# An attention and mixture-of-experts layer on one core: a new stage order, q and k split into bf16 parts on VectorE, and expert tiles of 128 rows

## The diff under test

Every stage gets a new place in STAGES. The a uses of the PSUM bank lie one to a block, mostly, and the transposes left over from the preparation (carry_stack 4 to 15) lie between blocks 0 and 28; before, the first sequence had them three by three behind blocks 0 to 3 and the later ones had four of them there. The shared expert's steps hang on stages instead of blocks. The split of q and k, which GpSimd (k_parts) and VectorE (q_part) did, is done by VectorE alone in five steps for each half, q and k together. The expert tiles have 128 rows instead of 256, and there are 72 of them instead of 40; two more PSUM banks and buffers let the hidden layer of a tile run two tiles ahead, and one copy moves a tile's weights and biases. The bias line is stored 16 times per head instead of 128 times, and read back in 8 transfers instead of one.

```diff
 STAGES = [
-    (0, "carry_stack", 12), (1, "carry_stack", 13), (2, "carry_stack", 14), (3, "carry_stack", 15),
-    (2, "carry_v", 3),
-    (0, "x_square", 0), (3, "x_var", 0), (3, "x_norm", 0), (5, "x_t", 0), (6, "x_t", 1),
-    *[(7 + t, "qkv", t) for t in range(TILES)],
-    (12, "qk_square", 0), (13, "qk_ss", 0), (14, "qk_rs", 0), (15, "qk_rs", 1), (15, "qk_rs", 2),
-    (16, "qk_n", 0), (16, "k_parts", 0), (17, "q_part", 0), (18, "q_part", 1), (19, "q_part", 2),
-    (15, "qk_square", 1), (18, "qk_ss", 1), (19, "qk_rs", 3), (20, "qk_rs", 4), (21, "qk_rs", 5),
-    (22, "qk_n", 1), (22, "k_parts", 1), (23, "q_part", 3), (24, "q_part", 4), (25, "q_part", 5),
-    (17, "v_mean", 0),
-    (23, "v", 0), (28, "v", 1), (38, "v", 2),
-    *[(27 + i, "stack", i) for i in range(4)],
-    *[(32 + i, "stack", 4 + i) for i in range(4)],
-    *[(38 + i, "stack", 8 + i) for i in range(4)],
-    (3, "o_t", 0), (4, "o_t", 1), (5, "y", 0), (6, "y", 1),
-    (7, "y_square", 0), (8, "y_var", 0), (9, "y_norm", 0), (10, "y_t", 0), (11, "y_t", 1),
-    *[(12 + c, "h", c) for c in range(FC)],
-    *[(16 + t, "z", t) for t in range(CT)],
-    *[(20 + c, "h", FC + c) for c in range(FC)],
-    *[(24 + t, "z", CT + t) for t in range(CT)],
-    (28, "centre", 0), (29, "c_square", 0), (30, "c_var", 0), (31, "x1", 0),
-    (33, "x1_t", 0), (34, "x1_t", 1), (35, "logits", 0),
-    (36, "shift_logits", 0), (37, "route", 0), (38, "route", 1), (39, "rank", 0),
-    (40, "place", 0), (41, "gates_t", 0), (42, "gates_t", 1), (43, "b2", 0), (44, "b2", 1),
-    (43, "scatter", 0), (47, "stored", 0),
+    (0, "carry_stack", 4),
+    (2, "x_square", 0), (2, "carry_stack", 5),
+    (3, "o_t", 0),
+    (4, "carry_stack", 6), (4, "o_t", 1),
+    (5, "carry_v", 3),
+    (6, "carry_stack", 7), (6, "x_var", 0),
+    (7, "x_norm", 0), (7, "carry_stack", 8), (7, "y", 0),
+    (8, "y", 1), (8, "x_t", 0),
+    (9, "x_t", 1), (9, "y_square", 0),
+    (10, "qkv", 0),
+    (12, "carry_stack", 9), (12, "y_var", 0),
+    (13, "qkv", 1),
+    (14, "qkv", 2),
+    (15, "qkv", 3), (15, "y_norm", 0),
+    (16, "y_t", 0), (16, "qk_square", 0), (16, "carry_stack", 10),
+    (17, "qkv", 4), (17, "qk_ss", 0),
+    (18, "qkv", 5), (18, "qk_rs", 0), (18, "qk_rs", 1),
+    (19, "qkv", 6), (19, "qk_rs", 2), (19, "y_t", 1),
+    (20, "h", 0), (20, "qkv", 7),
+    (21, "h", 1),
+    (22, "qk_square", 1), (22, "h", 2), (22, "qk_ss", 1), (22, "carry_stack", 11),
+    (23, "h", 3), (23, "qk_n", 0),
+    (24, "z", 0), (24, "carry_stack", 12), (24, "z", 1),
+    (25, "carry_stack", 13), (25, "qk_rs", 3),
+    (26, "z", 2), (26, "carry_stack", 14),
+    (27, "qk_rs", 4), (27, "z", 3),
+    (28, "carry_stack", 15), (28, "h", 4), (28, "split", 0),
+    (29, "h", 5), (29, "split", 1), (29, "split", 2), (29, "split", 3), (29, "split", 4),
+    (30, "h", 6),
+    (31, "qk_rs", 5), (31, "h", 7),
+    (32, "qk_n", 1), (32, "split", 5), (32, "z", 4),
+    (33, "split", 6), (33, "z", 5), (33, "v", 0), (33, "z", 6),
+    (34, "split", 7), (34, "z", 7),
+    (35, "centre", 0),
+    (36, "c_square", 0), (36, "c_var", 0), (36, "v_mean", 0),
+    (37, "split", 8), (37, "x1", 0),
+    (38, "x1_t", 0),
+    (39, "x1_t", 1), (39, "split", 9),
+    (40, "logits", 0), (40, "shift_logits", 0), (40, "stack", 0), (40, "route", 0),
+    (42, "route", 1),
+    (43, "rank", 0), (43, "stack", 1), (43, "place", 0), (43, "gates_t", 0), (43, "place", 1),
+    (44, "stack", 2),
+    (45, "gates_t", 1),
+    (46, "v", 1), (46, "b2", 0), (46, "scatter", 0), (46, "stack", 3),
+    (47, "b2", 1), (47, "v", 2), (47, "stored", 0),
 ]
...
 NEWTON = 3
-SHARED_EARLY = [(2, "hidden", 0), (7, "out", 0), (8, "add", 0), (8, "hidden", 1), (28, "out", 1), (28, "add", 1),
-                (29, "hidden", 2), (31, "out", 2), (31, "add", 2), (37, "hidden", 3), (39, "out", 3), (40, "add", 3),
-                (40, "hidden", 4), (44, "out", 4), (44, "add", 4)]
-NEARLY = len(SHARED_EARLY) // 3
+PE_SHARED = {("y", 1): [("out", 0), ("hidden", 1)], ("z", 7): [("out", 1), ("hidden", 2), ("out", 2)],
+             ("logits", 0): [("hidden", 3)], ("rank", 0): [("out", 3), ("hidden", 4)], ("b2", 0): [("out", 4)]}
+ACT_SHARED = {("y", 1): 1, ("z", 7): 2, ("route", 0): 3, ("rank", 0): 4}
+DVE_SHARED = {("y_var", 0): 0, ("centre", 0): 1, ("c_var", 0): 2, ("place", 1): 3, ("b2", 1): 4}
+NEARLY = 5
...
+USES_A = [(s, n) for row in ORDER for s, n in row if s in ("x_t", "qkv", "v_mean", "stack", "carry_stack")]
+OWN_A = [u for u in USES_A if u[0] != "carry_stack"]
+CARRY_A = [u for u in USES_A if u[0] == "carry_stack"]
+NOWN, NBOTH = len(OWN_A), len(USES_A)
+def a_at(bb, name, n):
+    if name == "stack" and n in CARRIED:
+        if isinstance(bb, int) and bb == BATCH - 1:
+            return NOWN + NBOTH * bb + CARRY_A.index(("carry_stack", n))
+        return NOWN + NBOTH * bb + USES_A.index(("carry_stack", n))
+    if later(bb):
+        return NOWN + NBOTH * (bb - 1) + USES_A.index((name, n))
+    return OWN_A.index((name, n))
+ALL_A = NOWN + NBOTH * (BATCH - 1) + len(CARRY_A)
...
-SLOTS = 2 * P
+SLOTS = P
...
 XBUF = 8
 WBUF = 4
+WCOLS = HIDDEN + FC * E + FC
 ETILES = -(-((PICKS - EXPERTS) // SLOTS + EXPERTS) // XBUF) * XBUF
+HBUF = 4
+XTBUF = 4
...
         ps = ctx.enter_context(nc.psum_tensor("ps", [P, 8, 512], F32))
...
-            kt_mem[:, 2048:3072], kt_mem[:, 3072:4096], *[probs[:, FC + 2 * n:FC + 2 * n + 2].rearrange("p a n -> p (a n)") for n in range(2)])]
-        x_b1 = k_mem[:, 2592:2592 + WBUF * FC].rearrange("p (k c) -> p k c", k=WBUF)
-        x_h = k_mem[:, 0:2 * FC * SLOTS].rearrange("p (k c n) -> p k c n", k=2, c=FC)
-        x_xt = k_mem[:, 2048:2048 + 2 * SLOTS].rearrange("p (k n) -> p k n", k=2)
-        x_rows = qt_mem[:, 0:XBUF * 2 * 132].rearrange("p (k s r) -> p k s r", k=XBUF, s=2)
-        x_y = kt_mem[:, 0:XBUF * SLOTS].rearrange("p (k s d) -> p k s d", k=XBUF, s=2)
+        all_w = big.rearrange("p (e n) -> p e n", e=EXPERTS)
+        wide = probs[:].rearrange("p a n -> p (a n)")
+        x_w = [wide[:, FC * CHUNK:FC * CHUNK + WCOLS], kt_mem[:, 1024:1024 + WCOLS], kt_mem[:, 2052:2052 + WCOLS],
...
+            sp.dma_start(bias_line, line.unsqueeze(1).to_broadcast([HEADS, REPEATS, TOEP])).then_inc(line_stored, 16)
             sp.wait_ge(line_stored, 16)
-            skewed = bass.AP(bias_line.tensor, P - 1, [[TOEP - 1, P], [P * TOEP, HEADS], [1, NEAR]])
-            sp.dma_start(bias_near[:], skewed).then_inc(bias_loaded, 16)
+            for first in range(0, P, REPEATS):
+                skewed = bass.AP(bias_line.tensor, P - 1 - first, [[TOEP - 1, REPEATS], [REPEATS * TOEP, HEADS], [1, NEAR]])
+                sp.dma_start(bias_near[first:first + REPEATS], skewed).then_inc(bias_loaded, 16)
             sp.dma_start(rows[PAD_ROW0:ROWS, :], pad_rows[EXPERTS * SLOTS:, :]).then_inc(pads_stored, 16)
...
+            sp.wait_ge(a_full, ALL_A)
             sp.wait_ge(near_added, NNEAR * BATCH)
-            sp.dma_start(all_w2, moe_w2.rearrange("e p n -> p e n")).then_inc(xw_loaded, 16)
+            for dst, src in ((all_w[:, :, 0:HIDDEN], moe_w1), (all_w[:, :, HIDDEN:HIDDEN + FC * E], moe_w2),
+                             (all_w[:, :, HIDDEN + FC * E:WCOLS], moe_b1)):
+                sp.dma_start(dst, src.rearrange("e p n -> p e n")).then_inc(xw_loaded, 16)
             sp.wait_ge(planned, 1)
...
-                    last = nc.tensor.transpose(ps[:, 6 + k % 2, P * h:P * (h + 1)], x_rows[:, k, h, 0:E], id_f[:])
-                last.then_inc(xt_ps, 1)
+                nc.tensor.transpose(ps[:, 6 + k % 2, 0:SLOTS], x_rows[:, k, 0:E], id_f[:]).then_inc(xt_ps, 1)
             def expert_hidden(i, k):
                 pe.wait_ge(xw_copied, XBUF * i + k + 1)
                 pe.wait_ge(xt_copied, XBUF * i + k + 1)
                 for c in range(FC):
-                    mm = nc.tensor.matmul(ps[:, 2 * (k % 2) + c // 2, SLOTS * (c % 2):SLOTS * (c % 2 + 1)],
-                                          x_w[k % WBUF][:, 0, P * c:P * (c + 1)], x_xt[:, k % 2, :], start=True, stop=True)
-                    if c % 2:
-                        mm.then_inc(xh_ps, 1)
+                    last = nc.tensor.matmul(ps[:, k % HBUF, SLOTS * c:SLOTS * (c + 1)], x_w[k % WBUF][:, P * c:P * (c + 1)],
+                                            x_xt[:, k % XTBUF, :], start=True, stop=True)
+                last.then_inc(xh_ps, 1)
             def expert_out(i, k):
-                pe.wait_ge(xh_done, FC * (XBUF * i + k + 1))
+                pe.wait_ge(xh_done, XBUF * i + k + 1)
                 pe.wait_ge(xy_copied, XBUF * i + k + 1)
-                for h in range(2):
-                    for c in range(FC):
-                        last = nc.tensor.matmul(ps[:, 4 + k % 2, P * h:P * (h + 1)], x_h[:, k % 2, c, P * h:P * (h + 1)],
-                                                x_w[k % WBUF][:, 1, E * c:E * (c + 1)], start=(c == 0), stop=(c == FC - 1))
+                for c in range(FC):
```

(144 more changed lines are left out.)

115 lines of the change are left out of this document (56 added, 59 removed).

## What the kernel has to compute

```python
xn = rms_norm(x, ln1_w)
q, k, v = heads(xn @ Wq), heads(xn @ Wk), heads(xn @ Wv)
q, k = normalize_kq(q), normalize_kq(k)
attn = (einsum("bqhd,bkhd->bhqk", q, k) + rel_bias[bucket]) * scale
attn = softmax(where(k_pos < q_pos, attn, -1e6))
y = einsum("bhqk,bkhd->bqhd", attn, v) @ Wo + x
a = relu(rms_norm(y, ln2_w) @ W1) @ W2 + y
x = layernorm(x + a)
gates = top2(softmax(x @ w_router.T))
acc = gelu(x @ Ws1.T + bs1) @ Ws2.T + bs2
acc += sum_e gates[e] * (gelu(x @ W1[e].T + b1[e]) @ W2[e].T + b2[e])
out = layernorm(x + acc / sqrt(1.25))
```

## Baseline

| | us |
|---|---|
| median of 3 runs | 938.01 |
| profiled execution, its own time | 934.25 |
| its span | 932.4 |
| TensorE (PE) busy | 747.2 (80%) |
| VectorE (DVE) busy | 546.9 (59%) |
| ScalarE (ACT) busy | 509.6 (55%) |
| GpSimd (POOL) busy | 367.0 (39%) |
| first matmul of scores in the chain of waits | at 74.95 |
| stretch 70 to 140 us: PE busy, granted clock | 56.19 of 70, 0.74 |
| stretch 300 to 465 us (about one full round): PE busy, granted clock | 144.70 of 165, 0.90 |
| stretch 640 to 735 us (rest of the last sequence, shared expert): PE busy | 81.84 of 95 |
| stretch 735 to 885 us (experts): PE busy, granted clock | 149.36 of 150, 1.00 |
| end of the span after the last expert (885 to 932 us): PE busy | 0.32 of 47 |

### One profiled run, no edit

The page is one execution under the profiler, slowest core; times in us unless marked ns, Lnnn a source line. Parts: engine busy times, 40 slices in busy tenths (PEclk is TensorE's granted clock), DMA queues, the critical chain, the costliest instruction groups (busy, mean ns, idle before and its releaser), DMA issues.

```text
span 932.4 us, 16784 instructions
## 1 busy us (share of the span) xinstructions
PE 747.2 (80%) x5139; PEld 405.1 (43%) x5139; DVE 546.9 (59%) x1410; ACT 509.6 (55%) x1204; POOL 367.0 (39%) x276
## 2 busy tenths in 40 slices
PE   3406986898996988998899899998888899999900
PEld 2203321233341443433433333325566699999900
DVE  3773389656488775478866555654144144444445
ACT  1104764778855667784477787765243344444405
POOL 4471135310544416344543320325145055555554
PEclk9856787799998989998899999979999999999955
DMA  6960000000000001000000300003001322222172
GB/s 173 97 164 1 1 1 1 1 2 1 1 2 1 2 1 47 5 1 1 1 2 24 115 1 1 2 15 122 1 4 49 90 72 68 68 71 77 42 191 90
DMA packets 43298, 37.49 MB, mean 40 GB/s; under 512 B 6247, under 2 KB 38290, under 8 KB 43058
## 3 DMA queue, kind: packets, MB, share of 16 engines
q1 hardware_dynamic: 38214, 26.79, 12.3%
q0 software_dynamic: 4608, 9.51, 3.1%
q10 hardware_dynamic: 396, 0.22, 0.1%
HBM read 21.76 MB, written 16.88 MB: 41 GB/s over the span
## 4 chain that ended last, share of the span: by engine, by line
PE 52%; DVE 20%; ACT 10%; issue 8%; POOL 5%; DMA 2%; SPq 1%; DVEq 0%; ACTq 0%; POOLq 0%
PE ps L537 11%; PE ps L523 8%; PE ps L737 8%; PE ps L727 7%; ACT probs L813 7%; DVE ps L1190 5%; PE ps L580 3%; DVE qk_n L1135 2%; PE ps L609 2%; PE ps L615 2%; DVE q_mem L1129 2%; PE ps L547 2%; PE ps L563 2%; POOL rows L989 2%; PE ps L720 1%
## 5 line engine op out<-in xcount | busy, mean ns | idle before, releaser
L813 ACT ACTIVATE probs<-ps 128x512 f32<-128x512 f32 (+4 forms) x768 | 322.4, 509 | 120.5 <-DVE ps L1190 78.8
L1190 DVE TENSOR_TENSOR ps<-ps,bias_near 128x256 f32<-128x256 f32 (+1 forms) x576 | 183.5, 381 | 95.8 <-PE ps L523 91.5
L523 PE MATMUL ps<-qt_mem,kt_mem 64*128 64x512 bf16 (+3 forms) x768 | 164.6, 354 | 56.1 <-ACT probs L813 40.4
L537 PE MATMUL ps<-probs,v_one 128*9 128x512 f32 (+3 forms) x1536 | 177.3, 536 | 0.5 <-ACT probs L813 0.5
L523 PEld LDWEIGHTS ps<-qt_mem,kt_mem 64*128 64x128 bf16 x768 | 46.2, 94 | 186.2 <-ACT probs L813 158.2
L1022 POOL DMA_INDIRECT picked<-kt_mem,qt_mem x80 | 79.1, 989 | 93.1 <-DVE kt_mem L1410 79.5
L849 ACT ACTIVATE k_mem<-ps,k_mem 128x256 f32<-128x256 f32 x160 | 67.1, 470 | 86.7 <-PE ps L727 85.7
L989 POOL DMA_INDIRECT rows<-stage,idx x64 | 61.8, 966 | 79.2 <-DVE idx L1286 60.9
L884 POOL TENSOR_TENSOR k_mem<-qk_n,ones_f 128x1024 bf16<-128x1024 f32 (+1 forms) x24 | 61.0, 2542 | 65.4 <-DVE qk_n L1113 64.2
L1410 DVE TENSOR_SCALAR kt_mem<-ps,qt_mem 128x128 f32<-128x128 f32 x80 | 24.4, 347 | 71.2 <-PE ps L737 71.2
L776 ACT COPY qt_mem<-ps 128x1024 bf16<-128x1024 bf16 x32 | 32.6, 1018 | 55.6 <-PE ps L580 55.5
(11 more groups left out here) (192 smaller groups left out, 1193.5 us busy)
## 6 DMA issues: line engine op xcount, KB each, us to landing
qt_mem<-rows SPq DMA_DIRECT2D x40, 130.0 KB, 2.2
bias_line<-y SPq DMA_DIRECT2D x1, 3072.0 KB, 34.4
xs<-in_x SPq DMA_DIRECT2D x4, 512.0 KB, 6.5
bias_near<-bias_line SPq DMA_DIRECT2D x1, 2048.0 KB, 8.3
q_mem<-in_moe_w SPq DMA_DIRECT2D x1, 2048.0 KB, 8.4
bias_near<-in_moe_w SPq DMA_DIRECT2D x1, 2048.0 KB, 10.8
qt_mem<-picked SPq DMA_DIRECT2D x4, 512.0 KB, 7.0
kt_mem<-picked SPq DMA_DIRECT2D x4, 512.0 KB, 7.2
```

The lines of the kernel that those rows point to most:

```text
L523: nc.tensor.matmul(ps[:, BANK_SCORES + s % SCORE_SLOTS, lo:CHUNK], k_t[part, pair, P * j:P * (j + 1)], q_t[part, pair, CHUNK * qc + lo:CHU ...
L537: mm = nc.tensor.matmul(ps[32 * h:32 * h + HD + 1, BANK_O, lo:CHUNK], v_one[:, j, GROUP * g + h, :], probs[:, (GROUP * i + h) % PROB_SLOTS ...
L813: nc.scalar.activation(probs[:, slot, lo:CHUNK], ps[:, bank, lo:CHUNK], ACT.Exp).then_inc(exp_done, 1)
L1190: nc.vector.tensor_tensor(bank, bank, bias_near[:, head, off:off + hi - lo], ALU.add).then_inc(near_added, 1)
```

## Measured

Faster: a run takes 8.4% less time than it did.

The changed kernel takes 857.54 us (median of 4 runs, 855.77 to 863.85) against 936.88 us: a ratio of 0.916, with a 95% interval of 0.912 to 0.920. The profiled execution has a span of 856.6 us against 932.4. In the table a round runs from its first exponential to that of the next (the last round to its last exponential), the experts from the first matmul of a hidden layer to TensorE's last.

A forecast was written before the change was run, and what follows sets the result against it. TensorE was taken to bound the experts and, less tightly, the rounds, and a chain of short dependent steps the start; 938 less 10, 5, 6, 12 and 2 gave 903 us, forecast as 902, range 876 to 924.

The forecast's parts named there:

- First round of scores: First round: left-over transposes no longer three to a block with read-outs in the chain, 14 us of TensorE idle; saves 6 us.
- Other rounds: Three later rounds: shorter split steps and stages spread one to a block return TensorE idle time; 4 us each, 12 saved.
- Experts: Expert tiles: 128 rows take half of 3.73 us, about 1.87; 134 us against 149, saving 13, perhaps 10 with seams.
- Start: Ahead of the first scores: GpSimd's steps leave the chain, bias set-up now precedes TensorE's first transposes; net 5 us saved.
- The last stretch and the end: After the rounds and at the kernel's end: the reordered shared expert saves 2 us.
- The way to end slower: Rounds: dependent stages behind one block cause recurring 3 to 6 us waits, outweighing the experts' gain; 950 us, chance of slower 0.04.

## Afterwards

### Why the prediction was wrong

The direction was right and the size was not: 902 us was forecast, in a range from 876 to 924, and 857.54 was measured. The step that failed is the one that sized the rounds of scores by TensorE's idle time: it gave them 18 us (6 in the first, 12 in the others), and they became 71.9 us shorter (561.6 to 489.7).

The main cause of the outcome is the new places of the stages between the blocks of scores. With the old split of q and k put back in the new order, the rounds were still 49.9 us shorter than before; with the new split in both kernels, the order alone made 61.9. Two pieces of the order were undone alone. The twelve transposes of q and k that the preparation leaves over for the rounds, put back three to a block, made the first round 16.0 us longer, and only in that round had the kernel before had them so (in all four rounds it cost 57.3 us, 914.26 us in all). VectorE's chain for q and k (sum of squares, inverse root, normalisation, split), crowded into twelve blocks, made the rounds 28.7 us longer.

- **First round of scores, 6 us forecast, 35.2 measured.** The forecast took the 14 us of TensorE's idle time between 70 and 140 us as what there was to gain. But only 17 of the 35 us are idle time (26.1 to 9.2 us in the round), and 18 are busy time. Some of these 18 are eight groups of transposes that moved to the last round; others are matmuls at the upper clock level, with a granted clock of 0.93 instead of 0.81. The transposes in threes show the second part by itself: with the same number of matmuls the round was busy for 7.4 us more, at 0.86.
- **Other rounds, 12 us forecast for three, 36.7 measured** (17.4, 18.1 and 1.2). The forecast let 4 of TensorE's 20 idle us a round come back. In round 2 the idle time fell by 8.8 us (19.0 to 10.2) and the busy time by 9.2 (129.0 to 119.8), at a granted clock of 0.96 instead of 0.93. ScalarE's waits, at its exponentials, for VectorE to add the position bias to the scores fell from 78.8 to 42.8 us over the four rounds. The time went from the second quarter of rounds 2 and 3 above all (46.5 to 32.0 us in round 2), where VectorE had nearly its whole chain for q and k among these sums.
- **What stays open.** Spreading that chain in the old order moved time from one quarter to the next and gained nothing (560.2 us of rounds against 561.6 with the old split, 553.5 against 551.6 with the new). From the old order with the new split and the chain spread to the changed kernel there are 14.6 and 16.1 us in rounds 2 and 3, and 31.2 in round 1, of which the spacing of the transposes explains some 16. Part of the other 15 us in round 1 is the eight groups of transposes that moved to the last round. What else of the order makes some 15 us a round was not isolated. One rival was not tested: twelve of the sixteen feed-forward steps of the sequence before stood in the second quarter too, beside the chain, and now four do. It can act in rounds 2 and 3 only, as round 1 has no sequence before it.
- **Experts, 10 us in the sum, 6.6 measured.** The mechanism was right: TensorE bounds them, VectorE and ScalarE fit, and a tile takes 1.895 us against the 1.87 forecast. The forecast's own tile times (149 and 134 us) lie 15 us apart, and it allowed up to 5 for seams. The longer tile costs 2.4 and the seams and waits 6.
- **Start, 5 us forecast, 5.0 measured.** Two terms stand in it. The new split is worth 7.7 us (first exponential at 77.8 us with the old split, 70.1 with the new), as GpSimd's multiplications left the chain. The rest of the change costs 2.7 (77.8 against 75.1 before): the set-up of the bias now comes ahead of TensorE's first transposes, which stand in the chain of waits at 20.07 us and not at 13.49. That this is the whole of the 2.7 was not tested.
- **The last stretch and the end, 2 us of gain forecast, 7.7 lost.** The rest of the last sequence grew by 9.0 us. The squares of y wait behind the scatter of the sequence before, in GpSimd's queue, 6.4 us longer than before, and behind TensorE's idle time the first eight feed-forward matmuls took 6.34 us instead of 3.80, at a granted clock of 0.71 (580 to 590 us).
- **The way to end slower** (lists gone through in order, several dependent stages behind one block) did not come about as a whole, as ScalarE's shorter waits above show. It is a real cost where an experiment made it: with the chain for q and k spread over the norm of the previous sequence, VectorE stood 4.7 us behind GpSimd, ScalarE 12.1 us, and that kernel took 938.61 us.

### What to carry to other kernels

Where engines go through fixed lists in order, side work costs by where it stands. Here one use of a shared bank behind each block hid its read-out; three behind a block cost nearly each read-out in full, and the block of main work behind them waited. Do not take TensorE's idle time as the ceiling of what a better order can give; where the granted clock is below 1, busy time can shrink too. To price a crowded place, put the crowd back into the good kernel as well: taking it out of the bad one gained nothing here, once because the freed work ran into another engine's queue, and once for a reason that was not found.

### What the runs showed of the hardware

VectorE's small operation on 128 columns with two inputs in SBUF (the first scalar_tensor_tensor of the inverse root) took 0.29 us in 21 of its 24 cases in the kernel before, and 1.86 us in the three where GpSimd had begun an operation on SBUF 0.3 us earlier; at 263.12 us that was one of 2.01 us. The Trainium skill, page "SBUF — State Buffer", section "SBUF: two separate sides", says that VectorE and GpSimd share a pair of ports as an exclusive lock, which whichever starts first holds for its whole instruction: on VectorE's side operations in a two-port mode or, against a GpSimd operation that reads SBUF, with two SBUF inputs. The trace agrees for two inputs in SBUF: the operation of 1.86 us ends within 0.2 us of GpSimd's.

In the changed order with the old split, VectorE's cast of 1536 columns took 3.52 us where GpSimd had begun 0.03 us before it, and 2.53 us where GpSimd had begun 0.5 us before it. It took 0.96 us where it began itself 0.04 us ahead of a GpSimd operation of 3.52 us (at 58.34 us), as long as with no GpSimd operation beside it (at 51.99 us).
